# Reading a block's sums by halves of the PSUM banks, with unread products in between

## The diff under test

The reads of a block's sums are made for banks 0 to 3 and then for banks 4 to 7, so there are four VectorE operations of half the size. TensorE waits for the first two, makes 16 products of the identity with itself (128 columns each) in columns 320 to 447 of banks 0 to 3, which nobody reads, clears banks 0 to 3, waits for the other two reads, clears banks 4 to 7 and goes on with the sums.

```diff
+    WARM = 16
...
-                for k in range(2):
-                    nc.vector.tensor_tensor(part[:, k, :, :, :],
-                                            acc[:, :, 0:CPB * 2 * D1].rearrange("p n (q k d) -> p k n q d", q=CPB, k=2)[:, k],
-                                            rowf[:, bass.ds(ib * CB, CB), bass.ds(2 * h + k, 1)]
-                                            .rearrange("p (n q) o -> p n q o", q=CPB)
-                                            .to_broadcast([P, NB, CPB, D1]), ALU.mult).then_inc(acc_read, 1)
+                for banks in (slice(0, NB // 2), slice(NB // 2, NB)):
+                    for k in range(2):
+                        nc.vector.tensor_tensor(part[:, k, banks, :, :],
+                                                acc[:, banks, 0:CPB * 2 * D1].rearrange("p n (q k d) -> p k n q d", q=CPB, k=2)[:, k],
+                                                rowf[:, bass.ds(ib * CB + banks.start * CPB, CB // 2), bass.ds(2 * h + k, 1)]
+                                                .rearrange("p (n q) o -> p n q o", q=CPB)
+                                                .to_broadcast([P, NB // 2, CPB, D1]), ALU.mult).then_inc(acc_read, 1)
 
             def add_parts(m):
-                dve.wait_ge(acc_read, ONE + 2 * m + 2)
+                dve.wait_ge(acc_read, ONE + 4 * m + 4)
...
-            with pe.Fori(0, BLOCKS) as m:
-                pe.wait_ge(acc_read, ONE + 2 * m)
-                pe.wait_ge(v_loaded, ONE + 16 * (ROUNDS - 1) * (m // NIB + 1))
-                for n in range(NB):
-
+            def clear(banks):
+                for n in banks:
                     nc.tensor.matmul(acc[:, n, 510:512], ident_bf[:, :], ident_bf[:, 0:2], start=True, stop=True,
                                      skip_group_check=True)
+
+            def keep_going():
+
+                for n in range(WARM):
+                    nc.tensor.matmul(acc[:, n % (NB // 2), 320:448], ident_bf[:, :], ident_bf[:, :], start=False, stop=False,
+                                     skip_group_check=True)
+
+            clear(range(NB // 2))
+            with pe.Fori(0, BLOCKS) as m:
+                pe.wait_ge(v_loaded, ONE + 16 * (ROUNDS - 1) * (m // NIB + 1))
+                pe.wait_ge(acc_read, ONE + 4 * m)
+                clear(range(NB // 2, NB))
                 with pe.Fori(0, ROUNDS) as jq:
                     sums(m, jq)
+                pe.wait_ge(acc_read, ONE + 4 * m + 2)
+                keep_going()
+                clear(range(NB // 2))
```

## The computation

```python
def _L0_gnn_ref(x, adj, W, a1, a2):
    Wh = jnp.einsum('ni,hio->hno', x, W)
    f1 = jnp.einsum('hno,ho->hn', Wh, a1)
    f2 = jnp.einsum('hno,ho->hn', Wh, a2)
    e = jax.nn.leaky_relu(f1[:, :, None] + f2[:, None, :], ALPHA)
    e = jnp.where(adj[None] > 0, e, NEG)
    attn = jax.nn.softmax(e, axis=-1)
    h = jnp.einsum('hnm,hmo->hno', attn, Wh)
    return jnp.transpose(h, (1, 0, 2)).reshape(N, H * OUT)
...
x = _layernorm(x + _L0_gnn_ref(x, adj, L0_gnn_W, L0_gnn_a1, L0_gnn_a2), axis=-1)
x = _layernorm(x + _L1_gnn_ref(x, adj, L1_gnn_W, L1_gnn_a), axis=-1)
x = _layernorm(x + _L2_gnn_ref(x, adj, L2_gnn_W, L2_gnn_a_l, L2_gnn_a_r), axis=-1)
x = _layernorm(x + _L3_gnn_ref(x, adj, L3_gnn_w_self, L3_gnn_w_neigh), axis=-1)
```

## The kernel as it stood

| what | value |
|---|---|
| time, median of 3 (range) | 4569.95 us (4567.8 to 4571.62) |
| the profiled execution: its own time, its span | 4567.74 us, 4565.9 us |
| busy: TensorE, VectorE, ScalarE | 3933.8 us (86%), 3914.8 us (86%), 3201.8 us (70%) |
| mean granted clock of TensorE | 0.929 of full speed |
| read of sums, L1249, 128x1040 f32, 96 times | mean 1229 ns |
| reciprocal, L1262, 128x16 f32 | median 246 ns |
| idle time of ScalarE's T (L1172) waiting for TensorE's products | 367.8 us |

### Its profile

How to read it: one execution, slowest core, us unless ns; L and a number is a source line. 1 busy time by engine, 2 the same in 40 slices (tenths; PEclk the granted TensorE clock), 3 DMA queues, 4 the chain that set the end, 5 groups by cost and what they waited for, 6 DMA issues and landing times. The chain is left out here.

```text
span 4565.9 us, 200816 instructions
## 1 busy us (share of the span) xinstructions
PE 3933.8 (86%) x85794; PEld 3517.1 (77%) x85794; DVE 3914.8 (86%) x6165; ACT 3201.8 (70%) x2276; POOL 238.2 (5%) x104
## 2 busy tenths in 40 slices
PE   6979999999998679999999999586999999998680
PEld 3459989898998338999989998433999999998350
DVE  7889999999999879999999999795777777776657
ACT  4569989999997339999999999443655556554421
POOL 1310000000000240000000000042000000000000
PEclk9989999999999899999999999797999999999775
DMA  8941011101110641111111100353010010100625
GB/s 323 375 167 46 24 37 32 46 28 37 37 37 9 224 173 44 37 37 42 28 37 32 46 28 23 110 203 122 14 40 29 21 49 18 51 18 9 221 95 218
DMA packets 264766, 361.52 MB, mean 79 GB/s; under 512 B 79713, under 2 KB 178017, under 8 KB 252417
## 3 DMA queue, kind: packets, MB, share of 16 engines
q1 hardware_dynamic: 260480, 352.42, 22.6%
q10 hardware_dynamic: 4224, 8.39, 0.5%
HBM read 242.35 MB, written 118.42 MB: 79 GB/s over the span
## 5 line engine op out<-in xcount | busy, mean ns | idle before, releaser
L1165 ACT ACTIVATE y<-f1b,f 128x2048 int8<-128x2048 f32 (+1 forms) x1536 | 2492.3, 1707 | 99.3 <-DVE w L1227 67.5
L1316 PE MATMUL acc<-val,S 128*128 x40960 | 1841.9, 202 | 52.5 <-issue 15.0
L1316 PE MATMUL acc<-val,T 128*128 x40960 | 1786.8, 200 | 1.3 <-ACT T L1172 1.3
L1316 PEld LDWEIGHTS acc<-val,S 128*128 128x128 bf16 x40960 | 1656.3, 99 | 103.2 <-issue 88.8
L1316 PEld LDWEIGHTS acc<-val,T 128*128 128x128 bf16 x40960 | 1627.3, 99 | 1.8 <-issue 1.6
L1205 DVE TENSOR_TENSOR y<-y,mask 128x1024 int32<-128x1024 int32 (+1 forms) x768 | 798.2, 1039 | 37.0 <-ACT y L1165 36.9
L1172 ACT ACTIVATE T<-w,ndelta 128x2048 bf16<-128x2048 int8 (+1 forms) x192 | 328.4, 1711 | 544.3 <-PE acc L1316 367.8
L1212 DVE TENSOR_SCALAR S<-y,beta 128x2048 bf16<-128x2048 int16 (+1 forms) x768 | 506.7, 660 | 172.2 <-PE acc L1316 172.0
L1216 DVE TENSOR_SCALAR T<-y,beta 128x2048 bf16<-128x2048 int16 (+1 forms) x768 | 507.4, 661 | 134.7 <-PE acc L1316 134.3
L1212 DVE TENSOR_SCALAR S<-w,beta 128x2048 bf16<-128x2048 int16 (+1 forms) x768 | 504.8, 657 | 0.6 <-PE acc L1316 0.6
L1227 DVE TENSOR_SCALAR w<-y 128x1024 int32<-128x1024 int32 (+1 forms) x768 | 455.9, 594 | 0.0
(11 more groups left out here) (189 smaller groups left out, 2105.9 us busy)
## 6 DMA issues: line engine op xcount, KB each, us to landing
adj_raw<-in_adj SPq DMA_DIRECT2D x64, 1024.0 KB, 7.8
values<-vh SPq DMA_DIRECT2D x64, 520.0 KB, 3.0
val<-values SPq DMA_DIRECT2D x64, 520.0 KB, 3.9
f1b<-f_rows SPq DMA_DIRECT2D x32, 1024.0 KB, 5.2
attended<-part SPq DMA_DIRECT2D x48, 512.0 KB, 3.3
values<-vh SPq DMA_DIRECT2D x32, 516.0 KB, 2.7
val<-values SPq DMA_DIRECT2D x16, 1032.0 KB, 5.4
x<-in_x SPq DMA_DIRECT2D x16, 1024.0 KB, 8.9
```

Source lines behind the costliest of these rows:

```text
L1165: nc.scalar.activation(sign_byte[k][:, 1 - byte, :], f1b[s][:, 0, :], ACT.Sign, bias=f12[:, U * jq + 2 * k + byte, bass.ds(H + h, 1)]).the ...
L1316: last = nc.tensor.matmul(acc[:, c // CPB, at:at + D1], M[u % 2][:, c * P:(c + 1) * P], val[:, U * jq + u, v0:v0 + D1], start=False, stop= ...
```

## A guess before measuring

VectorE was taken to limit the eight-head layers, TensorE the four-head layer. Gains of 38 us (30 x 1.28 written as 1.48 - 0.2) and 22 us, 60 of 4570, gave 4510 us; predicted 4512 us, range 4496 to 4570.

## On the chip

Faster: a run takes 0.8% less time than it did.

The changed kernel takes 4532.82 us (median of 4, 4531.34 to 4535.32) against 4570.64 us before, a ratio of 0.992 with a 95% interval of 0.9908 to 0.9932: 37.8 us or 0.8% faster. The forecast was 4512 us; the time lies in its range and 21 us above its point. The profiled execution took 4535.32 us, its span is 4533.5 us, and the mean granted clock rose from 0.929 to 0.937.

A forecast was written before the change was run, and what follows sets the result against it.

The forecast's parts named there:

- That the clock would hold at all ends: At block ends: TensorE idle 1.9 us instead of 3.12 no longer lowers the clock; full gain somewhat more than even chance.
- The sum: Over all block ends: 30 x (1.48 - 0.2) = 38 us plus 15 x (1.7 - 0.2) = 22 us, 60 us of 4570.
- a part of the gain: At block ends: only part of the full 60 us gain comes, given a quarter.
- What a spell costs: Behind each block end: 3.4 us at half speed, costing 1.48 us with eight heads and 1.7 us with four.
- Sums start no earlier, and the finer reads cost 0.2 us: At block ends: last bank read as late or later; two more VectorE operations at 0.1 us, 0.2 us per block.
- the time forecast for a clock that holds everywhere: Whole kernel: 60 us saved of 4570, giving 4510 us, if shorter idle time no longer brings the clock down.
- The strongest way to the other side: At block ends: clock falls all the same, cost 47 x 0.2 = 9 us, about 4582 us; slower given 0.15.

## Review

### Why the prediction was right in direction and too high in its gain

The main cause of the measured gain of 37.8 us (4570.64 to 4532.82 us): the 16 products that nobody reads keep TensorE's granted clock at full speed behind 19 of the 45 block ends, the points at which TensorE waits for VectorE to read the sums. Before, it fell behind all 45 for a spell of half speed, mostly 3.41 us long. With the split of the reads kept and the products left out, the clock fell behind all 45 again and the kernel took 4556.04 us. So 23 us are the products' and some 12 to 15 us the split's, the latter depending on which chip's time of before is taken (4567.72 or 4570.64 us); the changed kernel was not timed again beside the split alone, and by the ratios to before on each chip the products' part is 26 us and the split's 12.

- **That the clock would hold at all ends: wrong, and this is the step that failed.** The sum took all 30 eight-head and 15 four-head ends. It held at 12 and 7. The prediction said that no row showed how the clock answers to 1.9 us of idle time, and gave a part of the gain one chance in four; that was the case that came. Which ends are spared depends on the moment at which they come: all changes of the clock in a trace lie on one row of evenly spaced moments, and the ends with and without a spell separate by where between two of them the first read starts (eight heads: all 18 ends from 0.91 through 0 to 0.09 and from 0.43 to 0.61 of the way had a spell, the 12 at 0.40 and from 0.68 to 0.89 had none). So the number of 26 spells, and with it a part of the 4532.82 us, comes from how block lengths happen to fall on these moments.
- **What a spell costs: right in kind, too high in size with eight heads.** It was put at 1.48 us in the eight-head layers, where VectorE limits and waits only that long for the slow products, and at 1.7 us in the four-head layer, where TensorE limits. Between blocks of the changed kernel with a spell and without one it measured 1.06 us (73.42 and 72.36 us) and 1.59 us (64.76 and 63.17 us). The 1.48 us was read at one end, the one that starts at 1937.76 us, and its block is among the longest: before the change the eight-head blocks ran from 73.13 to 74.14 us, and this one took 74.11 us. VectorE's mean wait was 37.8 us over 30 ends, 1.26 us.
- **"Sums start no earlier, and the finer reads cost 0.2 us": wrong in sign.** The four reads take 2.52 us against 2.38 us, 0.14 us more. But half of the clears now runs before the last read is done, so with the split alone the sums began 0.57 us behind it against 0.81 us, 0.11 us sooner counted from the first read. Even where the clock fell, blocks of the changed kernel are 0.33 us (eight heads) and 0.15 us (four heads) shorter than before, a gain (about 0.1 us of the 0.33 because 7 of the 30 spells before were of twice the length, and none after) where the sum had a loss of 0.2 us. With four heads the sooner start accounts for it; with eight VectorE's waits for slow products fell as well, by 0.29 us per end with the split alone, and why by so much stays open.
- **The sum made again from measured terms:** 12 x 1.06 + 7 x 1.59 = 24 us from the spells avoided, and 30 x 0.33 + 15 x 0.15 = 12 us from the rest, 36 us in all. The two profiled executions differ by 32.4 us (4567.74 and 4535.32 us), the medians by 37.8 us. The 24 and 12 us agree with the parts found by leaving the products out.
- **What makes the clock hold everywhere: dense work of TensorE from the last sum to the next.** With 26 products in place of 16, which fill the pause before the second half of the reads, 11 ends kept a spell (4517.37 us); at the places where all 11 eight-head ends had one with 16 products, none of 13 had. With 28 more products ahead of the 16, in the banks not yet being read, which cut the 1.9 us of idle time to 0.35 us or less, no end had a spell at any place, and the kernel took 4510.02 us. That this is the time forecast for a clock that holds everywhere (4510 us) is partly luck: from the split alone to this kernel an eight-head block shortened by 1.03 us and a four-head block by 1.40 us, less than the 1.48 and 1.7 us of the sum, and the split's gain made up for it. The runs added products and took away idle time together, so which of the two the clock answers to is not told apart.
- **The strongest way to the other side**, that the clock falls at all ends and only the cost of about 9 us stays: the clock did fall at 26 ends, but there was no cost. Even the kernel with the split alone, where the clock fell everywhere, was 0.25% faster than before.

On the rule for such gaps, the Trainium skill, page "TensorE: Matmul & The Clock Gate", section "Why this matters for your kernels", advises to leave no idle gaps over about 3 us between bursts of matmuls. The kernel before, with 3.12 us (3.00 us in the four-head layer), agrees. By that rule the kernel with the reads split and no unread products, whose gaps are 1.91 and 0.96 us with four tiny products between them, should have kept the clock; it fell behind 45 of 45 ends, so here the measurement decides against the rule as a safe limit.

The same page, section "What's actually happening", says that the clock gate measures activity on a schedule of its own, which does not start over with the kernel, so that the point at which the clock changes differs from one time to the next. The traces agree: the changes lie on evenly spaced moments, and in the changed kernel the clock fell behind some ends and held behind others with the same work, by their place between these moments. That rests on the repeats within one trace; no run here moved the work against these moments and left all else alone.

### What to carry to other kernels

A short idle gap of TensorE can cost more behind it than in it: compare the same matmuls' time and the granted clock just after each gap, over all its repeats, before you price it. If products that nobody reads are to hold the clock up, fill the gap with them from end to end: a half-filled gap held it only at some repeats here, those that came at the right moments, so a change elsewhere that alters the length of a block can change their number. Banks that are next in line to be read are free for such products while the other half is read, if the second half of the reads waits for them.

### What the runs showed of the hardware that was not expected

- Idle stretches of 1.91 and 0.96 us (1.79 and 0.95 us in the four-head layer), with four tiny products between them, brought the granted clock to half speed (1.2 of 2.4 GHz) behind 45 of 45 ends; the same first stretch followed by 16 products did so behind 26 of 45, and followed by 26 products behind 11 of 45.
- The fall can come well behind the gap. In the changed kernel it came from 0 to 2.4 us after TensorE had resumed. At one end TensorE idled until 1858.01 us and ran over 2 us of products and sums at full clock before the fall (the slice from 1860.30 to 1861.00 us shows 0.55); at another it resumed at 590.59 us and was at half clock at once (0.51 from 590.60 to 591.60 us), so that the 16 unread products took 1.89 us in place of 1.07 us. What runs slow is the useful work in the first case, and in part the filling in the second.
- All changes of the granted clock in a trace lie on one row of evenly spaced moments, at block ends and elsewhere, and a loop can meet them in a fixed rhythm: with 26 products every third end of the second layer had a spell, five in all, 218.4 us apart. So a count of spells from one kernel is no measure of how well its filling works; the same places between the moments have to be compared (0.90 through 0 to 0.13: 11 of 11 eight-head ends with 16 products, 0 of 13 with 26).
- Small reads of PSUM are cheap to split: two reads of 1040 columns took 2.38 us, four of 520 took 2.52 us, so 0.07 us for each operation more.
